# A gated attention and FFN block: FFN by chunks of its middle layer, turns unrolled

**Trace summary.** How to read it: one execution, slowest core, us unless ns; L and a number is a source line. 1 busy time by engine, 2 the same in 40 slices (tenths; PEclk the granted TensorE clock), 3 DMA queues, 4 the chain that set the end, 5 groups by cost and what they waited for, 6 DMA issues and landing times.

```text
span 283.7 us, 5896 instructions
## 1 busy us (share of the span) xinstructions
PE 258.1 (91%) x1626; PEld 227.7 (80%) x1626; DVE 218.6 (77%) x805; ACT 132.2 (47%) x236; POOL 177.5 (63%) x205
## 2 busy tenths in 40 slices
PE   7778797879989899889999999989988999999996
PEld 6754485669968898779977997889877997998895
DVE  2699989996997879976997699887997699641021
ACT  3464556580296027730576029602673038604810
POOL 2465689589667835696377817784559736753910
PEclk9797999999999999999999999999999999999999
DMA  6962201303030203021110203020000000010001
GB/s 212 394 262 76 74 0 29 92 0 111 13 101 0 77 37 111 0 68 43 61 50 0 100 11 111 0 74 37 37 0 0 37 37 2 0 39 37 1 3 74
DMA packets 7007, 17.11 MB, mean 60 GB/s; under 512 B 816, under 2 KB 2384, under 8 KB 6736
## 3 DMA queue, kind: packets, MB, share of 16 engines
q1 hardware_dynamic: 6720, 16.77, 16.7%
q10 hardware_dynamic: 272, 0.16, 0.2%
HBM read 12.44 MB, written 4.19 MB: 59 GB/s over the span
## 4 chain that ended last, share of the span: by engine, by line
PE 38%; DVE 35%; issue 15%; ACT 5%; DVEq 2%; DMA 2%; POOL 1%; SPq 0%; ACTq 0%; POOLq 0%
DVE top L795 7%; DVE left L804 7%; PE y_ps L446 6%; DVE hid_lo L868 5%; PE y_ps L440 5%; PE y_ps L439 5%; DVE picked L813 4%; PE z_ps L417 3%; PE z_ps L415 3%; PE z_ps L416 3%; DMA xt_in<-x_t 2%; PE tr_ps L403 2%; PE y_ps L392 2%; PE sc_ps L360 2%; DVE score L781 2%
## 5 line engine op out<-in xcount | busy, mean ns | idle before, releaser
L1090 POOL TENSOR_TENSOR hid_lo<-hid,hid_hi 128x512 fp32r<-128x512 f32 x56 | 73.4, 1318 | 30.6 <-ACT hid L649 18.8
L439 PE MATMUL y_ps<-w_hi,hid_hi 128*128 128x256 f32 x248 | 61.8, 287 | 0.0
L648 ACT ACTIVATE hid_hi<-z_ps,small_in 128x512 fp32r<-128x512 f32 x60 | 41.4, 691 | 42.2 <-PE z_ps L417 39.5
L440 PE MATMUL y_ps<-w_lo,hid_hi 128*128 128x256 f32 x248 | 60.7, 283 | 0.0
L415 PE MATMUL z_ps<-x2nt_hi,w_hi 128*128 128x512 f32 x120 | 48.8, 406 | 0.0
L440 PEld LDWEIGHTS y_ps<-w_lo,hid_hi 128*128 128x128 f32 x248 | 47.4, 191 | 0.3
L439 PEld LDWEIGHTS y_ps<-w_hi,hid_hi 128*128 128x128 f32 x248 | 47.3, 191 | 0.5
L417 PE MATMUL z_ps<-x2nt_hi,w_lo 128*128 128x512 f32 x120 | 47.5, 396 | 0.0
L416 PE MATMUL z_ps<-x2nt_lo,w_hi 128*128 128x512 f32 x120 | 47.5, 396 | 0.0
L636 ACT ACTIVATE x2nt_hi<-tr_ps 128x512 fp32r<-128x512 f32 x16 | 9.6, 599 | 74.9 <-PE tr_ps L403 74.9
L446 PE MATMUL y_ps<-w_hi,hid_lo 128*128 128x256 f32 x248 | 36.5, 286 | 7.6 <-DVE hid_lo L868 7.6
(11 more groups left out here) (137 smaller groups left out, 509.3 us busy)
## 6 DMA issues: line engine op xcount, KB each, us to landing
x_all<-x SPq DMA_DIRECT2D x8, 512.0 KB, 3.5
out<-y SPq DMA_DIRECT2D x15, 256.0 KB, 2.0
xt_in<-x_t SPq DMA_DIRECT2D x7, 512.0 KB, 3.3
w_in<-w SPq DMA_DIRECT2D x2, 1024.0 KB, 8.2
wvo_in<-w_vo SPq DMA_DIRECT2D x1, 513.0 KB, 7.3
xt_in<-x_t SPq DMA_DIRECT2D x2, 256.0 KB, 6.3
ctx_in<-ctx_t SPq DMA_DIRECT2D x1, 462.0 KB, 8.0
stacked<-values SPq DMA_DIRECT2D x9, 32.0 KB, 1.9
```

The lines of the kernel that those rows point to most:

```text
L439: mm(dst, hid_hi[:, c, rows], w2_hi[:, c, :], start=c == 0, stop=False)
L440: mm(dst, hid_hi[:, c, rows], w2_lo[:, c, :], start=False, stop=False)
L648: func(hid_hi[:, c, :], banks[c % len(banks)][:], ACT.Relu, bias=b1[:, c:c + 1]).then_inc(hid_hi_made, 1)
L1090: nc.gpsimd.tensor_tensor(hid_lo[:, c, :], hid[:, c % HID_RING, :], hid_hi[:, c, :], ALU.subtract).then_inc(hid_lo_made, 1)
```

**Old kernel.**

- median of 3 runs: 287.51 us (285.68 to 287.72)
- profiled execution: 285.63 us, span 283.7 us
- PE busy: 258.1 us (91%)
- DVE busy: 218.6 us (77%)
- POOL busy: 177.5 us (63%)
- ACT busy: 132.2 us (47%)
- chain that ended last: PE 38%, DVE 35%, issue 15%, ACT 5%

**Computes.**

```python
# x: (4, 1024, 256), ctx: (4, 154, 256), F = 1024, all float32
def read(q_in, mem):                       # top_k = 32 of 154 keys
    q = q_in @ Wq.T + bq; k = mem @ Wk.T + bk; v = mem @ Wv.T + bv
    s = einsum('btd,bsd->bts', q, k) / sqrt(256)
    s = all but the 32 largest of each row set to -inf
    return softmax(s) @ v @ Wo.T + bo
x = x + tanh(g_xattn[0]) * read(layernorm(x), ctx)
x = x + tanh(g_ffn[0]) * (relu(layernorm(x) @ W1 + b1) @ W2 + b2)
```

**Patch.**

- The loop is written out, and the registers and extra semaphore steps for it are gone.
- `ffn_out` now takes one chunk of the middle layer for all four row tiles; the sums of the four tiles stay open in two PSUM banks through the turn. Chunk c of the second layer comes after chunk c + 2 of the first, and the attention's parts stand between chunks. High and low halves of the hidden layer are rings of four.
- All low halves of the hidden layer are made on GpSimd, those of W2 too (in four pieces, before the first turn). ScalarE makes the negated maxima and the copy of the picked columns.
- `tanh(g_ffn)` is applied in the output on VectorE in place of being folded into W2. The value bias is added by a one-row product into PSUM in place of a sum on GpSimd.
- Attention has a PSUM bank of its own; x2 has two buffers and takes the output in place. x is a ring of three groups.
- The last group's output is two pieces of two tiles.

The core of the diff:

```diff
-            def ffn_out(a, g, j):
...
-                for c in range(KF):
-                    if j == 0 and c == KF - 1:
-                        pe.wait_ge(hid_hi_made, KF * g + KF)
-                    mm(dst, hid_hi[:, c, rows], w2_hi[:, c, :], start=c == 0, stop=False)
-                    mm(dst, hid_hi[:, c, rows], w2_lo[:, c, :], start=False, stop=False)
-                for c in range(KF):
...
-                    last = mm(dst, hid_lo[:, c, rows], w2_hi[:, c, :], start=False, stop=c == KF - 1)
-                last.then_inc(ffn_made, 1)
+            def ffn_out(g, c):
+
+                slot = c % RING
+                if c == 0:
+                    if g == 0:
+                        pe.wait_ge(sbias_made, 2)
+                        pe.wait_ge(w2_lo_made, KF)
+                    else:
                         pe.wait_ge(y_made, 2 * g)
...
+                pe.wait_ge(hid_hi_made, KF * g + c + 1)
+                for j in range(TILES):
+                    dst = y_ps[j // 2][:, (j % 2) * D:(j % 2 + 1) * D]
+                    rows = slice(j * P, (j + 1) * P)
+                    mm(dst, hid_hi[:, slot, rows], w2_hi[:, c, :], start=c == 0 and j % 2 == 0, stop=False, skip_group_check=True)
+                    mm(dst, hid_hi[:, slot, rows], w2_lo[:, c, :], start=False, stop=False, skip_group_check=True)
+                pe.wait_ge(hid_lo_made, KF * g + c + 1)
+                for j in range(TILES):
+                    dst = y_ps[j // 2][:, (j % 2) * D:(j % 2 + 1) * D]
+                    rows = slice(j * P, (j + 1) * P)
+                    last = mm(dst, hid_lo[:, slot, rows], w2_hi[:, c, :], start=False, stop=c == KF - 1, skip_group_check=True)
+                    if c == KF - 1 and j % 2 == 1:
+                        last.then_inc(ffn_made, 1)
...
# TensorE, one turn
+                ffn_in(g, 0)
+                ffn_in(g, 1)
+                ffn_in(g, 2)
+                ffn_out(g, 0)
+                if has_a:
+                    transpose_picked(a, 0)
+                ffn_in(g, 3)
+                ffn_out(g, 1)
+                if has_a:
+                    attend(a, 0)
+                ffn_in(g, 4)
+                if has_n:
+                    if g == 0:
+                        pe.wait_ge(other_keys_lo_made, 1)
+                    scores(n, 0)
+                ffn_out(g, 2)
+                if has_a:
+                    transpose_picked(a, 1)
+                ffn_in(g, 5)
+                ffn_out(g, 3)
+                if has_a:
+                    transpose_x2n(a, 0)
+                    attend(a, 1)
+                ffn_in(g, 6)
+                ffn_out(g, 4)
+                ffn_in(g, 7)
+                if has_n:
+                    scores(n, 1)
+                ffn_out(g, 5)
+                if has_a:
+                    transpose_x2n(a, 1)
+                ffn_out(g, 6)
+                ffn_out(g, 7)
...
# ScalarE
+            def copy_rest(a, p):
+                act.wait_ge(picked_made, TILES * a + 2 * p + 2)
...
+                func(rest[:, :, 1:3, 0:SR], rest[:, :, 0:1, 0:SR].to_broadcast([P, 2, 2, SR]), ACT.Copy).then_inc(rest_copied, 1)
...
# VectorE: output in place, before the first turn, and one turn
+                nc.vector.scalar_tensor_tensor(rows, y_ps[p][:].rearrange("p (j d) -> p j d", j=2), tanh_g[:, 1:2], rows,
+                                               ALU.mult, ALU.add).then_inc(y_made, 1)
...
+            residual(0, 0)
+            pick(0, 1)
+            stats_x(1)
+            pt_to_lo(0, 1)
+            stats_x(2)
+            residual(0, 1)
+            scale_scores(1, 0)
+            x2nt_to_lo(0, 0)
+            topk_round(1, 0, 0)
+            topk_round(1, 0, 1)
+            x2nt_to_lo(0, 1)
+            topk_round(1, 0, 2)
...
+                if g > 0:
+                    output(g - 1, 0)
                     output(g - 1, 1)
-                if a is not None:
+                if has_a:
                     topk_round(a, 0, 3)
                     pick(a, 0)
-                    copy_rest(a, 0)
-                    invert(a, 0)
                     scale_scores(a, 1)
                     topk_round(a, 1, 0)
                     topk_round(a, 1, 1)
                     pt_to_lo(a, 0)
                     topk_round(a, 1, 2)
                     topk_round(a, 1, 3)
+                    residual(a, 0)
                     pick(a, 1)
...
+                if has_n:
+                    scale_scores(n, 0)
+                    topk_round(n, 0, 0)
+                if has_a:
                     pt_to_lo(a, 1)
...
+                if has_n:
+                    topk_round(n, 0, 1)
+                if has_a:
+                    x2nt_to_lo(a, 0)
                     residual(a, 1)
...
+                if n + 1 < GROUPS:
+                    stats_x(n + 1)
+                if has_a:
+                    x2nt_to_lo(a, 1)
+                if has_n:
+                    topk_round(n, 0, 2)
...
# GpSimd, before the first turn
+            normalise_x2(0, 0)
+            rstd_x(1)
+            w2_to_lo(0)
+            normalise_x2(0, 1)
+            w2_to_lo(1)
+            rstd_x(2)
+            other_keys_to_lo()
```

More of the change, by code:

```diff
@@ L26 @@
 KF = F // P
-HID_RING = 4
+RING = 4
+X_RING = 3
+LAG = 2
 SR = S - P
@@ L30 @@
 ROUNDS = TOPK // 8
-STEPS = 4 * ROUNDS + 1
+STEPS = 4 * ROUNDS
 SCALE = float(D) ** -0.5
@@ L115, in gated_block @@
         stats1 = sb("stats1", [P, TILES, 6])
-        mv1 = sb("mv1", [P, TILES, 2])
-        norm1 = sb("norm1", [P, 2, TILES])
+        mv1 = [sb(f"mv1_{i}", [P, TILES, 2]) for i in range(2)]
+        norm1 = [sb(f"norm1_{i}", [P, 2, TILES]) for i in range(2)]
         xt_in = sb("xt_in", [P, KD, GROUP])
@@ L130, in gated_block @@
         pt_lo = sb("pt_lo", [P, 2 * P], f32r)
-        x2 = sb("x2", [P, TILES, D])
+        x2 = [sb(f"x2_{i}", [P, TILES, D]) for i in range(2)]
         stats2 = sb("stats2", [P, TILES, 6])
@@ L248, in _ @@
                     sp.dma_start(stacked[32 * r:32 * (r + 1), b - 1, :], values[32 * (b - 1):32 * b, B + 1, :]).then_inc(rest_moved, 16)
[L249 to L260, removed]
+            for g in range(GROUPS):
+                if g > 0:
+                    store(g - 1, 0)
+                    store(g - 1, 1)
+                else:
+                    load_x(3)
+                if g + 3 < GROUPS:
+                    load_xt(g + 3)
+                if g + 4 < GROUPS:
+                    load_x(g + 4)
             store(GROUPS - 1, 0)
[L262 to L265, removed]
+            store(GROUPS - 1, 1)
+            sp.wait_ge(y_stored, 16 * 2 * GROUPS)
         @block.tensor
@@ L284, in project_keys @@
                     pe.wait_ge(ctx_loaded[h], 16)
+                if h == 1 and m == 0:
+                    pe.wait_ge(sbias_made, 1)
+                if h == 1 and m == 1:
+                    pe.wait_ge(bv_scaled, 1)
                 for k in range(KD):
@@ L379, in attend @@
                 pe.wait_ge(pt_lo_made, 4 * a + 2 * p + 2)
[L380 to L384, removed]
-                else:
-                    pe.wait_ge(x2_made, TILES * a + 2)
+                if p == 1:
+                    pe.wait_ge(x2_made, TILES * a + 2)
+                else:
+                    pe.wait_ge(vals_lo_made, 2 if a < PER_BATCH else 4)
+                    if a > 0:
+                        pe.wait_ge(x2nt_lo_made, 2 * a)
                 b = a // PER_BATCH
                 for t in range(2):
-                    dst = y_ps[0][:, t * D:(t + 1) * D]
+                    dst = att_ps[:, t * D:(t + 1) * D]
                     rows = slice(t * P, (t + 1) * P)
[L391 to L395, removed]
+                    mm(dst, pt_hi[:, 0, rows], vals_hi[:, b, :], start=True, stop=False)
+                    mm(dst, pt_hi[:, 0, rows], vals_lo[:, b, :], start=False, stop=False)
+                    mm(dst, pt_lo[:, rows], vals_hi[:, b, :], start=False, stop=False)
+                    last = mm(dst, pt_hi[0:96, 1, rows], vals_rest[0:96, b, :], start=False, stop=True)
                 last.then_inc(att_made, 1)
@@ L399, in transpose_x2n @@
                 pe.wait_ge(x2n_made, TILES * a + 2 * p + 2)
-                pe.wait_ge(pt_lo_made, 4 * a + 2 * p + 2)
+                if p == 0:
+                    pe.wait_ge(pt_lo_made, 4 * a + 4)
+                else:
+                    pe.wait_ge(x2_made, TILES * a + 4)
                 for k in range(KD):
                     for t in range(2):
-                        last = pe.transpose(tr_ps[p][:, (2 * k + t) * P:(2 * k + t + 1) * P],
+                        last = pe.transpose(xn_ps[p][:, (2 * k + t) * P:(2 * k + t + 1) * P],
@@ L523, in _ @@
             pe.wait_ge(keys_lo_made, KD)
-            sweep(pe, turn)
+            scores(0, 0)
+            fold_values(0)
+            fold_values(1)
+            fold_value_bias()
+            project_keys(1, 0)
+            values_of(0)
+            values_of(1)
+            scores(0, 1)
+            project_keys(1, 1)
```

(207 more changed lines are left out.)

542 lines of the change are left out of this document (142 added, 400 removed).

**Predicted.** The prediction took TensorE to set the pace, busy for 29.0 of a 30.9 us turn. Its terms, 9 + 1 - 3 - 0.7, were put at about 6.5 us less: 281 us, range 275 to 288.

**Outcome.** Run time went down by 4.8%.

The changed kernel took 272.34 us (median of 10 runs, 270.24 to 273.38), against 285.4 us for the kernel before, also over 10 runs: a ratio of 0.9523, 95% interval 0.9487 to 0.9558. The ratio is taken from the fast runs of both kernels, so it differs a little from the quotient of the two medians. The profiled spans are 270.6 and 283.7 us, 13.1 us apart.

The account below looks back on a forecast made before the run.

Parts of the forecast that it names:

- a turn was put at 29.4 us: Loop turn: should fall from 30.9 us to about 29.4 us, with TensorE's large products left as they are.
- a window of 28.8 us: Kernel before, turn beginning at 228.7 us: TensorE busy for 28.3 of 28.8 us, cited in support of the 29.4 us turn.
- The five middle turns: Loop turns: among the six turns forecast to save 1.5 us each, about 9 us in all.
- Turn 0: First turn, idle for 4.6 us: gives back about 1 us, no longer having W2's low half on VectorE.
- Turn 6: One of the six turns forecast to save 1.5 us each.
- The work off VectorE: Each turn: about 4 us off VectorE (26.5 to about 22.5), 1.3 us added to GpSimd; neither should bind.
- what removes the wait for low halves: FFN: each chunk's low half is wanted only after another first-layer chunk, so the 7.6 us total wait goes.
- The work before the first turn: Prologue: third group's statistics on VectorE and W2's low halves on GpSimd cost 2 to 3 us.
- The end: Last turn: two sums finished together cost about 0.7 us more.
- The way to a slower kernel: Attention's fixed places: another 2 us wait per turn, turns above 31 us, about 291 us; slower by over 1%: 0.11.
- the forecast's comparison: Last low half of the hidden layer: 2.4 us a turn on VectorE against 1.3 us for the same shape on GpSimd.

**Why the prediction was wrong: the direction and mechanism held, the size of a turn did not.**

**The main cause of the outcome.** TensorE's own work in a middle turn is 28.5 us. The kernel before took 30.9, because TensorE waited in each turn for the last low half of the hidden layer (1.1 us shown as idle) and for VectorE's transposed probabilities (0.8 us). The changed kernel's new order removes both: its five middle turns went from 154.3 to 142.5 us, 11.8 of the 13.1 us between the two profiles. Eight partial kernels show how much each part does:

| FFN | next group's scores | VectorE | middle turn, us |
|---|---|---|---|
| by tile (the kernel before) | late | loaded | 30.9 |
| by tile, loop written out | late | loaded | 30.6 |
| by tile, last low half on GpSimd | late | less loaded | 30.6 |
| by tile | late | relieved | 30.3 |
| by chunks | late | loaded | 29.7 |
| by tile | early | relieved | 29.0 |
| by tile | early | loaded | 28.7 |
| by chunks | early | loaded | 28.5 to 28.7 |
| by chunks | late | relieved | 28.6 |
| by chunks (the changed kernel) | early | relieved | 28.5 |

"Loaded" means that VectorE makes the negated maxima, the copy of the picked columns and the last low half. The turns are those in the middle of the kernel, all at a granted clock of 1.00. They compare better than whole times: the changed kernel's own executions spanned 268.4 us at a mean granted clock of 0.998 and 270.5 to 271.6 us at 0.987. Relieving VectorE alone gives 0.6 us a turn. The chunks bring the turn to 29.7 us, and the early scores, about 12 us into a turn instead of 23, to 28.7, each with VectorE loaded. By tile with early scores, the relieved kernel is 0.3 us a turn slower than the loaded one; these two also differ in GpSimd's order, and the cause was not isolated. The gains don't add, because TensorE's 28.5 us is a floor that two or three of these steps reach together. The kernels with a new order also have the changed kernel's written-out turns, its PSUM bank for the attention, its second buffer for x2 and its output in place; these were not undone one by one, so part of the 0.9 or 1.9 us that each order gives over the 30.6 us of the written-out loop may be theirs.

**Why the last low half came late.** The new order removes this wait in more than one way, and the runs don't part them. In turns 0 to 5 of the kernel before, VectorE's subtraction for the last low half ran beside a long GpSimd subtraction and took 2.4 to 2.7 us; in turn 6 no such piece ran beside it, it took 0.69 us, and TensorE didn't wait for it (rows in the last section). In the turn that begins at 106.46 us it started at 123.19 us and ended at 125.56, and TensorE's product for it started at 125.62. With 0.69 us it would have ended at about 123.9 us, and by the usual distance between starts TensorE wanted it at about 124.3. By this estimate from the rows, the wait came from VectorE's piece running beside GpSimd's, and not from how much work VectorE had. In the three kernels with a new order and this piece on VectorE the piece took 0.69 or 0.70 us in 21 of its 24 executions, and 1.27 at most. With the old order and the piece on GpSimd, which also parts it from the long one, a turn still took 30.6 us, so that alone doesn't give the whole gain. No run moved GpSimd's long piece alone.

**The step that failed: a turn was put at 29.4 us.** It measured 28.5. That figure came from a window of 28.8 us with TensorE busy for 28.3, taken as nearly free of waste. But the window was cut across turns 5 and 6, turn 6 has eight score products fewer than a loop turn, and busy time isn't work: matmuls overlap. The timeline of the kernel before around its two waits in a turn (start us, us, then the idle before it in brackets) shows it:

```profile
114.44 0.39 PE L416 MATMUL z_ps<-x2nt_lo,w_hi 128*128 128x512 f32 x1
114.68 0.40 PE L417 MATMUL z_ps<-x2nt_hi,w_lo 128*128 128x512 f32 x1
115.84 0.38 PE L392 MATMUL y_ps<-vals_hi,pt_hi 128*128 x1 [0.77 <-DVE pt_hi L831]
...
125.62 0.38 PE L446 MATMUL y_ps<-w_hi,hid_lo 128*128 128x256 f32 x1 [1.15 <-DVE hid_lo L868]
```

The first products start every 0.23 or 0.24 us and last 0.40. The one after the wait starts 1.16 us after the last, so 0.93 us is lost, and only 0.77 is shown as idle. The one at 125.62 us starts 1.43 us after the last, where 0.12 is usual: 1.31 us lost, 1.15 shown. Over a loop turn, 1.9 us of idle time stood for 2.3 to 2.4 us lost. Had the lost time been read from the distance between starts, the floor would have come out at about 28.6. The Trainium skill, "Perfetto Trace Analysis", Identifying the Most-Contended Engine, says that matmul busy time is a poor measure of TensorE's room because the instructions are pipelined; this trace agrees, with 29.0 us busy in a turn that holds 28.5 us of work. The five middle turns were forecast to give 1.5 us each and gave 2.4: 4.3 us of the miss.

**Turn 0 was forecast to give about 1 us, and gave 4.3.** Six turns were to give 1.5 us each (the five of the loop and turn 6) and the first turn 1 us. Again a window cut by eye hid it: it was read as 30.8 us and is 33.0, with waits of 1.8, 1.5 and 1.3 us. In the changed kernel it takes 28.8, and holds more work: there both halves of a group's scores are made in one turn, where the kernel before makes the second half a turn later. These are eight products that take about 1.0 us, so about 5.3 us of lost time went from turn 0. The 3.3 us between 1 and 4.3 are part of the miss. Turn 6 was to give 1.5 us and gave 1.4, but this was luck: about 1.0 us of it is the eight score products that stand a turn earlier now, and only about 0.4 us is lost time removed.

**The work off VectorE was given too much weight.** VectorE's busy time fell from 26.5 to 21.5 us a turn (22.5 was said). But with the new order kept and the three pieces given back, about 1.8 us a turn, the kernel took 272.0 us, no longer than the changed one; with the work taken off in the old order it took 278.6 us, and its turns 30.3, in which VectorE idled 6.7 us. That TensorE waits for VectorE doesn't mean that VectorE has too much to do: in a loop turn of the kernel before it idled 4.5 us. It got its inputs too late, or was held up inside an instruction. The forecast did name the chunks as what removes the wait for low halves, and with the chunks alone no such wait is left. It passed over the early scores: with them alone, neither of the two waits is left in turns 2 to 5.

**What held.** The work before the first turn was to grow by 2 to 3 us and grew by 3.4; which of its new pieces did it was not isolated. The end was to grow by 0.7 us, and grew by 0.9. The way to a slower kernel, TensorE held up at its fixed places by VectorE's strict order with the residual ahead of the second pick, didn't come: no such wait is in a middle turn of the changed kernel.

**The base.** The forecast started from 287.5 us, the median of three runs; ten runs gave 285.4. That is 2.1 of the 8.7 us between 281 and 272.3. The rest is in the saving: its terms add up to 6.3 us (about 6.5 was written), the profiles show 13.1. The middle turns make 4.3 us of that difference and turn 0 makes 3.3; the longer start and end and turn 6 take about 0.7 off.

**What to carry to other kernels.**

Take an engine's floor from the distance between the starts of its instructions inside a stretch without waits, over a window that begins and ends at the same instruction of two successive turns; busy time and idle time both mislead for pipelined matmuls. Where the bottleneck engine waits for one that has idle time itself, look for how early that engine could get its inputs before you move work off it: scores issued 11 us earlier brought the turn to within 0.2 us of the floor with all of VectorE's pieces left on it. Before you price a piece by its duration, look at what the other engines ran beside it: the same piece took 2.4 us in five loop turns and 0.69 in turn 6. And when several remedies aim at the same floor, test each alone, since together each looks needless.

**What the runs showed of the hardware that was not expected.**

**The same subtraction on VectorE took 2.4 us or 0.69 us, by what GpSimd did.** In the kernel before, lines of VectorE and of GpSimd in one loop turn, and VectorE's in turn 6:

```profile
123.19 2.37 DVE L868 TENSOR_TENSOR hid_lo<-hid,hid_hi 128x512 fp32r<-128x512 f32 x1 [0.55 <-issue]
122.63 2.38 POOL L1047 TENSOR_TENSOR xt_lo<-xt_in,xt_hi 128x1024 fp32r<-128x1024 f32 x1
...
246.28 0.69 DVE L868 TENSOR_TENSOR hid_lo<-hid,hid_hi 128x512 fp32r<-128x512 f32 x1 [0.54 <-issue]
```

VectorE's instruction, with two inputs in SBUF, starts while GpSimd's runs and ends 0.55 us after it. In turn 6 GpSimd has no such piece beside it. In the new order with that piece back on VectorE, the same shape over its eight times:

```profile
L779 DVE TENSOR_TENSOR hid_lo<-hid,hid_hi x8: 692/694/1003, 68.9 to 262.4; 128x512 fp32r<-128x512 f32 x8
```

(shortest, median and longest in ns). The longest started at 68.93 us, 0.83 us after a GpSimd subtraction of 1.28 us, and ended 0.55 us after it, too. So the 2.4 us was mostly a wait inside the instruction, and the forecast's comparison, 2.4 us on VectorE against 1.3 on GpSimd, was not one of speed. The Trainium skill, "SBUF — State Buffer", Who interferes with whom, states that a VectorE instruction with two SBUF inputs contends with a GpSimd instruction that reads SBUF; both kernels' rows agree. No run here varied this alone.

**A long wait of TensorE cost more than itself.** With the FFN by tile and GpSimd's work badly ordered in the first turn, TensorE idled 4.0 us, its granted clock went from 1.00 to 0.50 (from the 2.4 GHz level to that of 1.2 GHz), and that turn took 35.4 us where the ones behind it took 29.0: 6.4 us for a wait of 4.0. The Trainium skill, "TensorE: Matmul & The Clock Gate", What's actually happening, describes these two levels and an idle engine's fall to the lower one; the trace agrees. The waits in the turns of the kernel before, 1.8 us at the longest, left the clock at 1.00.
